# Weight ring extended into used value storage, output products of one token tile held back for layer norm 3

**Profiler page.** The page is one execution under the profiler, slowest core; times in us unless marked ns, Lnnn a source line. Parts: engine busy times, 40 slices in busy tenths (PEclk is TensorE's granted clock), DMA queues, the critical chain, the costliest instruction groups (busy, mean ns, idle before and its releaser), DMA issues.

```text
span 336.1 us, 5472 instructions; the slowest of 8 cores (333.0 to 336.1 us)
## 1 busy us (share of the span) xinstructions
PE 317.9 (95%) x2007; PEld 281.6 (84%) x2007; DVE 234.3 (70%) x405; ACT 215.2 (64%) x369; POOL 152.3 (45%) x128
## 2 busy tenths in 40 slices
PE   6599989899999999989799999999999989999996
PEld 5488789789989889877689999998887779898984
DVE  2698567645745546786788887898997546966753
ACT  3385673775775775657776786787776538856540
POOL 1126573269269478484342544543415442252500
PEclk9699999999999999999999999999999999999999
DMA  6511423555435436332420403213101413575601
GB/s 192 215 62 46 144 65 113 153 174 185 129 125 187 131 123 191 126 127 62 126 64 0 126 8 120 68 59 125 62 2 33 156 65 124 152 227 188 190 0 62
DMA packets 11260, 37.88 MB, mean 113 GB/s; under 512 B 1497, under 2 KB 1753, under 8 KB 11234
## 3 DMA queue, kind: packets, MB, share of 16 engines
q1 hardware_dynamic: 11234, 37.54, 35.5%
HBM read 37.01 MB, written 0.52 MB: 112 GB/s over the span
## 4 chain that ended last, share of the span: by engine, by line
PE 68%; POOL 10%; DVE 7%; ACT 6%; DMA 4%; issue 2%; SPq 1%; ACTq 0%
PE PS L132 21%; PE PS L133 20%; PE PS L134 20%; PE PS L1129 4%; POOL WORK L405 3%; POOL RK L402 3%; DMA RAW<-wkv 2%; POOL W_lo L277 2%; PE PS L346 2%; DMA RAW<-wb 2%; ACT W_hi L272 2%; DVE XN L882 1%; POOL SSK L400 1%; DVE XN L310 1%; DVE ST L297 1%
## 5 line engine op out<-in xcount | busy, mean ns | idle before, releaser
L277 POOL TENSOR_TENSOR W_lo<-RAW,W_hi 128x1024 fp32r<-128x1024 f32 x38 | 93.1, 2454 | 80.2 <-ACT W_hi L272 80.2
L272 ACT ACTIVATE W_hi<-RAW 128x1024 fp32r<-128x1024 f32 x68 | 71.3, 1054 | 16.0 <-PE PS L134 6.4
L132 PE MATMUL PS<-XTh,W_hi 128*128 128x256 f32 x208 | 59.2, 285 | 0.0
L133 PE MATMUL PS<-XTl,W_hi 128*128 128x256 f32 x208 | 58.9, 283 | 0.0
L134 PE MATMUL PS<-XTh,W_lo 128*128 128x256 f32 x208 | 58.9, 283 | 0.0
L277 DVE TENSOR_TENSOR W_lo<-RAW,W_hi 128x1024 fp32r<-128x1024 f32 x30 | 45.0, 1499 | 15.7 <-ACT W_hi L272 15.3
L132 PEld LDWEIGHTS PS<-XTh,W_hi 128*128 128x128 f32 x208 | 39.7, 191 | 0.6
L133 PEld LDWEIGHTS PS<-XTl,W_hi 128*128 128x128 f32 x208 | 39.7, 191 | 0.6
L134 PEld LDWEIGHTS PS<-XTh,W_lo 128*128 128x128 f32 x208 | 39.7, 191 | 0.0
L132 PE MATMUL PS<-W_hi,CTX_OR_PROBS 128*128 128x512 f32 x64 | 26.4, 412 | 5.5 <-DVE W_lo L277 3.7
L637 ACT ACTIVATE PS<-PS,NB,RQ 128x512 f32<-128x512 f32 x32 | 23.9, 747 | 10.0 <-DVE NB L871 10.0
(11 more groups left out here) (161 smaller groups left out, 793.8 us busy)
## 6 DMA issues: line engine op xcount, KB each, us to landing
RAW<-wb SPq DMA_DIRECT2D x24, 512.0 KB, 3.9
RAW<-wd SPq DMA_DIRECT2D x20, 512.0 KB, 3.9
RAW<-wc SPq DMA_DIRECT2D x16, 512.0 KB, 3.4
RAW<-wkv SPq DMA_DIRECT2D x8, 512.0 KB, 4.7
RAW<-ctx_t SPq DMA_DIRECT2D x2, 256.0 KB, 4.5
X<-x SPq DMA_DIRECT2D x1, 512.0 KB, 6.7
RAW<-wa SPq DMA_DIRECT2D x1, 256.0 KB, 3.4
out<-X SPq DMA_DIRECT2D x1, 256.0 KB, 2.1
```

What stands on the lines that cost most here:

```text
L132: nc.tensor.matmul(out, a_hi, b_hi, start=first, stop=False)
L133: nc.tensor.matmul(out, a_hi, b_lo, start=False, stop=False)
L272: nc.scalar.activation(W_hi[:, i % RING, :], RAW[:, slot, :], ACT.Copy).then_inc(w_hi, 1)
L277: ops.tensor_tensor(W_lo[:, i % RING, :], RAW[:, raw_of(i)[0], :], f32(W_hi[:, i % RING, :]), ALU.subtract).then_inc(w_lo[LO_ON_VECTOR[i]], 1)
```

**Timings so far.**

| What | us or share |
|---|---|
| time, median of 3 runs (lowest to highest) | 336.68 (336.58 to 337.77) |
| the profiled execution's own time, and its span | 337.83, 336.1 |
| busy share: PE, DVE, ACT, POOL | 95%, 70%, 64%, 45% |
| PE busy in the stretch from 265.5 to 276.0 us | 8.71 of 10.50 |
| PE busy in the stretch from 276 to 330 us | 54.00 of 54.00 |
| layer norm 3, tile 1: residual, statistics (two), GpSimd (two), scaling, transposes, ScalarE copy | 0.72, 0.69, 0.18, 0.23, 0.58, 0.55, 0.66, 0.60 |
| second expert starts (`expert_in(1)`) | 277.09 |

**Computes.**

```python
x = x + tanh(g_xattn[0]) * L0_xattn(layernorm(x), ctx)      # softmax attention on a context
x = x + tanh(g_ffn[0])   * L0_ffn(layernorm(x))             # SwiGLU, 2048 hidden
# 16 heads of 128; q and k RMS-normalised; 512 keys
q = rmsnorm((layernorm(x) @ Wq).heads); k = rmsnorm((ctx @ Wk).heads); v = (ctx @ Wv).heads
x = x + tanh(g_xattn[1]) * (softmax(q @ k.T / sqrt(128)) @ v).merge @ Wo
# 8 experts of 256 hidden, top 2, and a shared one of 512 hidden
xf = layernorm(x); logits = xf @ gate_w
gates = top-2 softmax(logits) at their experts, else 0
x = x + tanh(g_ffn[1]) * (sum_e gates[e] * (gelu(xf @ w1[e] + b1[e]) @ w2[e] + b2[e]) + shared(xf))
```

**Patch.** The ring of four weight slots gets six more from heads 0 to 11's values (`V012`), each pair free once its four heads' products are done. Weight tiles are assigned to the ten slots by a table (`SLOT`); their copies and subtractions have a fixed place in the program (`FIRST_LOADS` early and `SECOND_LOADS` late in a head, `EXPERT_LOADS` in an expert), up to five tiles of the experts being loaded before the first of them begins. The low parts of the first two `w2` tiles go from VectorE to GpSimd. Token tile 1's output products of heads 6 to 15 are held back: those of heads 6 to 8 are done at heads 13 to 15, that of head 9 just ahead of tile 0's last one, and those of heads 10 to 15 behind it. Layer norm 3 is reordered so that VectorE finishes tile 0's scaling ahead of tile 1's residual. Gate logits of tile 1 follow the first half of the first expert (`first_expert_in`), whose matmuls with the low part of the tokens come last in each block.

```diff
-WARM_UP, KEEP_WARM = 7, (6, 5)
+WARM_UP, KEEP_WARM = 7, (7, 2)
...
-OUT_FIRST = {h: [(h - 1, t) for t in range(T)] for h in range(1, H)}
-for _h, _late in ((9, []), (10, []), (11, []), (12, []), (13, [(8, 1), (9, 1)]), (14, [(10, 1)]), (15, [(11, 1)])):
-    OUT_FIRST[_h] = [(_h - 1, 0)] + _late
-OUT_LAST = [(12, 1), (13, 1), (15, 0), (14, 1), (15, 1)]
+HELD = 6
+OUT_FIRST = {h: [(h - 1, 0)] + [(h - 1, 1)] * (h - 1 < HELD) for h in range(1, H)}
+OUT_FIRST[13] += [(6, 1)]
+OUT_FIRST[14] += [(7, 1)]
+OUT_FIRST[15] += [(8, 1)]
+OUT_LAST = [(9, 1), (15, 0)] + [(h, 1) for h in range(10, H)]
...
-FIRST_RELEASES = {h: [("Wq", h // 2 + 1)] for h in range(1, 12, 2)}
-SECOND_RELEASES = {h: [("Wo", h // 2 - 1)] for h in range(3, 10, 2)}
-FIRST_RELEASES[14] = [("Wo", 4), ("Wq", 7)]
-SECOND_RELEASES[15] = [("Wo", 5)]
+FIRST_LOADS = {1: [("Wo", 1)], 3: [("Wq", 4)], 5: [("Wq", 5)], 7: [("Wq", 6)], 9: [("Wq", 7)], 10: [("Wo", 6)], 11: [("Wo", 7)],
+               12: [("w1", 0)], 13: [("w1", 1)], 14: [("w2", 0)], 15: [("w1", 2)]}
+SECOND_LOADS = {3: [("Wo", 2)], 5: [("Wo", 3)], 7: [("Wo", 4)], 9: [("Wo", 5)]}
+EXPERT_LOADS = {g: [("w1", g + 3)] * (g < 7) + [("w2", g + 2)] for g in range(8)}
...
-LO_ON_VECTOR = [tile[0] in ("g", "d", "w2") or tile in (("V", 0), ("K", 1), ("K", 2), ("V", 2)) for tile in TILES]
+LO_ON_VECTOR = [tile[0] in ("g", "d") or tile[0] == "w2" and tile[1] >= 2 or tile in (("V", 0), ("K", 1), ("K", 2), ("V", 2)) for tile in TILES]
...
+        def slot_parts(s):
+            if s < RING:
+                return W_hi[:, s, :], W_lo[:, s, :]
+            v = V012[:, (s - RING) // 2, (s - RING) % 2].rearrange("p c n -> p (c n)")
+            return v[:, 0:TILE], v[:, TILE:2 * TILE]
...
             act.wait_ge(raw_ld[slot], 16 * loads)
-            if i >= RING:
-                act.wait_ge(*tile_done(TILES[i - RING]))
-            nc.scalar.activation(W_hi[:, i % RING, :], RAW[:, slot, :], ACT.Copy).then_inc(w_hi, 1)
+            k = before_in_slot(i)
+            if k is not None:
+                act.wait_ge(*tile_done(TILES[k]))
+            elif SLOT[i] >= RING:
+                act.wait_ge(pv_mm, 4 * ((SLOT[i] - RING) // 2 + 1))
+            nc.scalar.activation(slot_parts(SLOT[i])[0], RAW[:, slot, :], ACT.Copy).then_inc(w_hi, 1)
...
+                load_lo(pool, nc.gpsimd, ("w2", 1))
                 ln_rsqrt(pool, 3)
-                tile_after(("Wo", PAIRS - 2))
-                tile_after(("Wo", PAIRS - 1))
...
                 nc.scalar.activation(WARM[:, 0:1], ONE[:, 0:1], ACT.Gelu).then_inc(warm, 1)
-                tile_after(act, ("Wo", PAIRS - 2))
+                tile_hi(act, TILE_AT[("w2", 1)])
...
-                for t in range(T):
-                    residual(t, wo_mm, wo_count(H - 1, t), 2, c_acc)
-                    if t:
-                        ln_scale(dve, 3, t - 1)
-                    dve.wait_ge(c_acc, t + 1)
-                    ln_stats(dve, 3, t)
-                ln_scale(dve, 3, T - 1)
-                for t in range(T):
-                    ln_lo_part(dve, 3, t)
-                lo_after(dve, nc.vector, ("Wo", PAIRS - 2))
+                residual(0, wo_mm, wo_count(H - 1, 0), 2, c_acc)
+                dve.wait_ge(c_acc, 1)
+                ln_stats(dve, 3, 0)
+                ln_scale(dve, 3, 0)
+                residual(1, wo_mm, wo_count(H - 1, 1), 2, c_acc)
+                dve.wait_ge(c_acc, 2)
+                ln_stats(dve, 3, 1)
+                ln_lo_part(dve, 3, 0)
+                ln_scale(dve, 3, 1)
+                ln_lo_part(dve, 3, 1)
...
+                def first_expert_in():
+
+                    wait_tile(pe, ("w1", 0))
+                    wh, wl = parts(("w1", 0))
+                    for i in range(IC):
+                        for x, w_, done in ((XTh, wh, ln_hi), (XTh, wl, ln_hi), (XTl, wh, ln_lo)):
+                            pe.wait_ge(done, T * 4)
+                            for c in range(DC):
+                                w = slice(c * GCOLS + i * P, c * GCOLS + (i + 1) * P)
+                                last = nc.tensor.matmul(PS[:, E1_BANK[0], i * N:(i + 1) * N], w_[:, w], x[:, c, :],
+                                                        start=c == 0 and x is XTh and w_ is wh, stop=c == DC - 1 and x is XTl)
+                        last.then_inc(e1_mm, 1)
...
-                for t in range(T):
-                    keep_warm(KEEP_WARM[t], Q_BANK)
-                    ln_transpose(pe, 3, t)
-
+                ln_transpose(pe, 3, 0)
+                keep_warm(KEEP_WARM[0], Q_BANK)
                 pe.wait_ge(gate_lo, 1)
                 pe.wait_ge(c_acc, T)
...
-                last.then_inc(lgt_mm, 1)
-                expert_in(0)
+                gate_logits(0)
+                ln_transpose(pe, 3, 1)
+                keep_warm(KEEP_WARM[1], Q_BANK)
+                first_expert_in()
+                gate_logits(1).then_inc(lgt_mm, 1)
                 pe.wait_ge(lgt, 1)
```

More of the change, by code:

```diff
@@ L100, with before_in_slot @@
 TILE_AT = {tile: i for i, tile in enumerate(TILES)}
-LO_ON_VECTOR = [tile[0] in ("g", "d", "w2") or tile in (("V", 0), ("K", 1), ("K", 2), ("V", 2)) for tile in TILES]
+HOLD_AT = TILE_AT[("Wo", QUADS - 1)]
+BASE = [TILE_AT[tile] % RING for tile in (("Wo", 1), ("Wo", 2), ("Wq", 6), ("Wq", 5))]
+SLOT = [i % RING for i in range(HOLD_AT)]
+SLOT += [{("Wo", 3): 4, ("Wq", 6): BASE[2], ("Wo", 4): 5, ("Wq", 7): BASE[3], ("Wo", 5): 6, ("Wo", 6): 7, ("Wo", 7): BASE[0],
+          ("w1", 0): BASE[1], ("w1", 1): BASE[2], ("w2", 0): BASE[3], ("w1", 2): 8, ("w2", 1): 9}[tile]
+         for tile in TILES[HOLD_AT:TILE_AT[("w1", 3)]]]
+SLOT += [([4, 5, 6, 7] + BASE[:3] + [BASE[3], 8, 9])[n % 10] for n in range(len(TILES) - len(SLOT))]
+def before_in_slot(i):
+    return max((j for j in range(i) if SLOT[j] == SLOT[i]), default=None)
+LO_ON_VECTOR = [tile[0] in ("g", "d") or tile[0] == "w2" and tile[1] >= 2 or tile in (("V", 0), ("K", 1), ("K", 2), ("V", 2)) for tile in TILES]
 def lo_count(i):
@@ L256, in raw_of @@
             return slot, (i + 2) // RAW_SLOTS + (slot > 0)
+        def slot_parts(s):
[3 more added lines that the diff above has]
+            return v[:, 0:TILE], v[:, TILE:2 * TILE]
         def parts(tile):
-            slot = TILE_AT[tile] % RING
-            return W_hi[:, slot, :], W_lo[:, slot, :]
+            return slot_parts(SLOT[TILE_AT[tile]])
         def wait_tile(pe, tile):
@@ L269, in tile_hi, with load_lo @@
             act.wait_ge(raw_ld[slot], 16 * loads)
-            if i >= RING:
-                act.wait_ge(*tile_done(TILES[i - RING]))
-            nc.scalar.activation(W_hi[:, i % RING, :], RAW[:, slot, :], ACT.Copy).then_inc(w_hi, 1)
+            k = before_in_slot(i)
[4 more added lines that the diff above has]
+            nc.scalar.activation(slot_parts(SLOT[i])[0], RAW[:, slot, :], ACT.Copy).then_inc(w_hi, 1)
         def tile_lo(eng, ops, i):
             eng.wait_ge(w_hi, i + 1)
-            ops.tensor_tensor(W_lo[:, i % RING, :], RAW[:, raw_of(i)[0], :], f32(W_hi[:, i % RING, :]),
-                              ALU.subtract).then_inc(w_lo[LO_ON_VECTOR[i]], 1)
+            hi, lo = slot_parts(SLOT[i])
+            ops.tensor_tensor(lo, RAW[:, raw_of(i)[0], :], f32(hi), ALU.subtract).then_inc(w_lo[LO_ON_VECTOR[i]], 1)
+        def load_lo(eng, ops, tile):
+            if LO_ON_VECTOR[TILE_AT[tile]] == (ops is nc.vector):
+                tile_lo(eng, ops, TILE_AT[tile])
         def lo_after(eng, ops, tile):
@@ L530, in _ @@
                         query_rms((h + 1) // 2)
-                    for tile in FIRST_RELEASES.get(h, []) + SECOND_RELEASES.get(h, []):
-                        tile_after(tile)
+                    for tile in FIRST_LOADS.get(h, []) + SECOND_LOADS.get(h, []):
+                        load_lo(pool, nc.gpsimd, tile)
+                load_lo(pool, nc.gpsimd, ("w2", 1))
                 ln_rsqrt(pool, 3)
-                tile_after(("Wo", PAIRS - 2))
-                tile_after(("Wo", PAIRS - 1))
-                for tile in EXPERT_TILES:
-                    tile_after(tile)
+                for g in EXPERT_LOADS:
+                    for tile in EXPERT_LOADS[g]:
+                        load_lo(pool, nc.gpsimd, tile)
             @block.scalar
@@ L674, in _ @@
                         nc.scalar.activation(CP[:, 0, 512 * j:512 * (j + 1)], PS[:, T_BANK + j, :], ACT.Copy).then_inc(c_t_hi, 1)
-                    for tile in FIRST_RELEASES.get(h, []):
-                        tile_after(act, tile)
+                    for tile in FIRST_LOADS.get(h, []):
+                        tile_hi(act, TILE_AT[tile])
                     if h == 0:
@@ L689, in _ @@
                         square_queries((h + QUERY_LEAD) // 2, 0)
-                    for tile in SECOND_RELEASES.get(h, []):
-                        tile_after(act, tile)
+                    for tile in SECOND_LOADS.get(h, []):
+                        tile_hi(act, TILE_AT[tile])
                     if h % 2 == 0 and h + 2 < H:
@@ L714, in _ @@
```

(19 more changed lines are left out.)

**Predicted.** TensorE was taken to bound the kernel, so only its idle and filler time could be won. The terms -1.05 + 2.45 - 1.5 + 1.3 gave +1.2 us, trimmed for better hiding to 337.5 us, range 335.8 to 338.8 us.

**After the run.** New time over old: 1.011, so slower.

The change made the kernel slower: 340.79 us (median of 4 runs, 340.25 to 340.88) against 336.63 us for the kernel before (now the median of four runs, 336.07 to 337.77), a ratio of 1.011 (95% interval 1.009 to 1.013; it is estimated from all runs, so it is not exactly the quotient of the medians). The profiled execution took 340.78 us, its span is 339.0 us. The forecast had been 337.5 us.

The account below looks back on a forecast made before the run.

Parts of the forecast that it names:

- The experts behind run as before.: Experts after the first: claimed to take the same time as in the kernel before, so no term in the sum.
- The head loop ends 1.05 us earlier.: Attention's head loop: heads 7 and 8 give 0.9 us, head 14 about 0.15 us, head 13 nothing; about 1.05 us won.
- Eight products behind the loop instead of five cost 2.45 us.: End of attention: three more output products add 2.06 us, less cover for head 15's split some 0.4 us; 2.45 us lost.
- From there to the first expert 5.8 us instead of 7.3 us.: Tile 1's last product to first expert: own chain 4.8 us plus about 1.0 us late start of residual 1; 1.5 us won.
- 1.3 us lost by the exposed logits.: Behind the first expert: tile 1's gate logits (0.72 us) and the wait for their copy (0.6 us) lie exposed.
- The sum, +1.2 us.: Whole kernel: -1.05 + 2.45 - 1.5 + 1.3 = +1.2 us, with some taken off for what hides better than counted.
- The named way to a slower time, a fall of the granted clock around layer norm 3,: Idle stretches there drop the clock to 1.2 GHz, the first expert's 2.9 us double, ending near 340.5 us; no chance of its own.

**Why the prediction was wrong.**

**What the runs showed as the cause.** The change copies each expert's weights one expert earlier. That accounts for the larger part of the loss: with the copies put one expert later, and everything else of the change kept, the kernel took 338.64 us against 336.87 us for the kernel before on the same chip, and the ratio fell from 1.011 to 1.0042. In the change, GpSimd's subtraction of a weight tile's low part (2.4 us) runs beside the gate ranking, the short VectorE instructions that choose the top two logits. Two of them, 0.28 and 0.17 us long in the kernel before, took 2.55 and 2.40 us. So VectorE made the low part of the second expert's activations late, and TensorE waited 1.24 to 1.41 us for it on every core. With two of these subtractions (the low parts of the weight tiles w1 3 and 4) moved from GpSimd to VectorE, the ranking was fast again and this wait was gone on every core.

That run was slower all the same, 345.54 us. TensorE now waited 3.0 to 4.5 us for the third expert's low part. The gates' exponential, which the change had put behind two weight copies on ScalarE, stood behind a copy that waited 2.50 us for its DMA, and the moved subtraction stood on VectorE behind the exponential. Most of that wait is made by the moved subtraction and a further held low part; for the change itself the rows give an estimate of some 0.4 us. With the exponential put back between the two copies, as in the kernel before, the long wait was gone and the ratio was 1.007, with the early copies kept.

Of the some 2.7 us that the early copies cost the change (4.16 us less the 1.4 us of the other terms below), TensorE's wait for the second expert is about half. The rest was not taken apart by a run of its own; the trace has further waits of 0.2 to 0.65 us on four cores, each just behind a low part held beside a GpSimd subtraction, and the time is that of the slowest core.

The page "SBUF — State Buffer" of the Trainium skill, section "Who interferes with whom", states that a VectorE instruction with two SBUF inputs contends with a GpSimd instruction that reads SBUF, that tensor_scalar can do so in a two-port mode, and that the later of the two is held for the whole of the earlier. The trace agrees: the tensor_tensor took 2.55 us beside a 2.42 us subtraction that had begun 0.02 us earlier, and the tensor_scalar 2.40 us beside one of 2.39 us. It says as well that an instruction with at most one SBUF input, outside the two-port modes, does not contend. The trace agrees: layer norm's aggregate of the statistics, which began 0.55 us after a 2.40 us subtraction, took its usual 0.18 us.

**Point by point.**

- *"The experts behind run as before."* This step failed: the experts were priced at nothing. From the first to the tenth expert's activation the kernel before takes 48.5 us, the change 50.5 to 51.6 us; 0.4 us of that is the end of the exposed logits, the rest goes with the earlier copies. The only ground given was that TensorE bounds this stretch, which told of the kernel before. What the diff moves on GpSimd and ScalarE beside the gate ranking was not weighed. The trace of the kernel before already had the price: VectorE's own subtraction of a weight tile takes 1.22 us there, and 2.54 us where it begins inside one of GpSimd's.

```profile
287.61 1.22 DVE L277 TENSOR_TENSOR W_lo<-RAW,W_hi 128x1024 fp32r<-128x1024 f32 x1
...
289.77 2.40 POOL L277 TENSOR_TENSOR W_lo<-RAW,W_hi 128x1024 fp32r<-128x1024 f32 x1 [4.51 <-ACT W_hi L272]
...
290.71 2.54 DVE L277 TENSOR_TENSOR W_lo<-RAW,W_hi 128x1024 fp32r<-128x1024 f32 x1
```

- *The head loop ends 1.05 us earlier.* It ended 0.77 us earlier. Heads 7 and 8 gave 1.0 us and head 14 0.25 us, as forecast or better; head 9 became 0.48 us longer, which was not foreseen. By the trace VectorE holds it, busy for 5.01 of 5.12 us there; no run tested that.
- *Eight products behind the loop instead of five cost 2.45 us.* From head 15's probability copy to the end of tile 1's last product, counted as in the prediction (up to where the next matmul can begin), it takes 9.13 us instead of 6.50 us: 2.63 us.
- *From there to the first expert 5.8 us instead of 7.3 us.* It is 5.55 us. The GpSimd subtraction ahead of layer norm's inverse roots does delay tile 1's residual: with it moved to VectorE the first expert's activation came 0.6 us earlier. Its price had been put at 1.0 us.
- *1.3 us lost by the exposed logits.* From the first expert's start to the second's it takes 4.51 us instead of 3.23 us: 1.28 us.
- *The sum, +1.2 us.* Up to the second expert's start the measured terms are -0.77 + 2.63 - 1.76 + 1.28 = +1.4 us. The mechanism of these four steps was right; that their sum came so near is partly luck, since the errors of 0.2 to 0.3 us have different signs. The run without the early expert copies agrees: its ratio of 1.0042 (1.0022 to 1.0061) is 1.4 us of 337 us (0.7 to 2.1 us). Cutting the sum to 0.8 us for things that might hide better had no ground in the rows.
- *The named way to a slower time, a fall of the granted clock around layer norm 3,* did not happen: the clock is 1.00 from 262 to 330 us in the change. That the 340.5 us given for it lies near the measured 340.79 us is coincidence.

**What to carry to other kernels.**

A helper engine's work that is moved to an earlier place is to be read for what runs beside it there. A 2.4 us GpSimd subtraction cost nothing where VectorE had no such instruction to start; beside a chain of short VectorE instructions that read two operands from SBUF, each collision cost nearly its whole length (0.28 us became 2.55 us). Copying weights before the raw buffer has them puts a wait for DMA into an engine's program order, and whatever stands behind that wait is delayed with it: here one exponential of 0.21 us ran 10.7 us behind the first expert's activation instead of 7.0 us. And an edit that takes a suspected wait away by moving work to another engine can make a new one there; read where the time went before the theory is given up or kept.

**What the runs showed of the hardware.**

TensorE's waits of up to 1.41 us in the experts left the granted clock at 1.00 on all cores of the change. With the low parts of w1 tiles 3 and 4 moved to VectorE, waits of 3.0 to 4.5 us were followed on seven of eight cores by 0.50, the lower level, for 3.5 to 7 us, in which an output product's matmul of 0.39 us took 0.63 us; on the eighth core a wait of 3.21 us left it at 1.00. The fall is part of why moving the subtractions alone made the kernel slower: two cores with equal waits of 3.2 us differ by 1.4 us over the experts, with the fall and without it.
